# Perceiver kernel: a new order of TensorE, VectorE and ScalarE in the first stage, own PSUM banks per result, values computed once, expert weights loaded between tokens

## The chip, the cores and the metric

One core of a Trainium2 chip runs the whole program in one launch. The metric is the time on the device in microseconds (us). All data are float32; a float32 product appears in the trace as two matmul records.

## The reference

The input x has 64 sequences of 64 tokens with 256 features, the context 64 x 256 tokens with 256 features. Six residual blocks follow one another:

```python
x = x + L0_xattn(layernorm(x), ctx)   # own layernorm again, gamma, beta; 16 heads of 64; tanh(gate) on the result
x = x + L0_attn(layernorm(x))         # 16 heads of 16, one extra learned key and value; scores over a temperature
x = x + L0_ffn(layernorm(x))          # per group of 16 tokens, each of 64 experts takes its best token
x = x + L1_xattn(layernorm(x), ctx)   # 16 heads of 16, bias by relative position
x = x + L1_attn(layernorm(x))         # causal, keeps the best keys of each row only
x = x + L1_ffn(layernorm(x))          # one linear layer with scales and bias
```

In the first block every context token gets 1024 key and 1024 value features (w_kv is 256 x 2048). In the second block queries, keys and values come from one 256 x 768 matrix.

## The kernel before

The program has three stages. Stage A computes the first two blocks in 32 rounds, stage B the expert block in 4 chunks of 8 tiles of 128 tokens, stage C the last three blocks in 32 rounds. A round is 2 sequences of x (128 rows) with their 512 context rows. Between the stages x goes through DRAM.

Each engine has its own program, written out by hand, and the engines meet at counted semaphores only. Nothing plans the order: what a line of an engine's program waits for holds up everything behind it on that engine.

`round_a` (L717 for TensorE, L1357 for ScalarE, L1646 for VectorE) is software pipelined. In round r TensorE attends for round r and, between those steps, makes keys, values and queries of round r+1. The first call (r = -1, L953) only prepares, the last (L957) only attends. On TensorE a round is:

- `heads` (L835): for 8 pairs of heads, `scores(i)`, one key fill `keys(i)`, `transposed_probs(i-1)` and `outputs(i-2)`. VectorE takes the row maximum (L1708) and copies the transposed probabilities (L1715), ScalarE takes the exponentials (L1388) and copies the keys.
- Then, in the order of L934: value fills 0 to 7 of the next round, put between the transposition of the attention result (`rows`), `projection` (L857), the transposition of the normalized x of the second block (`own_x`), its queries and keys, its values (`own_values`, L879), its scores (L892, L896), the transposition of its probabilities (`own_probs`), the next round's x (`normal_x`), the second block's outputs (`own_outputs`, L916), the next queries, `own_rows`, the transposed context of round r+2 (L764), and `own_projection`.

PSUM has 8 banks. Four of them serve under names with a count each: bank 6, `left`, is emptied by ScalarE (`move`, L1369), bank 7, `right`, by VectorE; banks 4 and 5, `for_act` and `for_dve`, serve the second block, emptied by ScalarE and VectorE. `fill(side, ...)` (L727) waits until everything that was put into that bank before has been moved out. So two fills of `left` in a row have ScalarE's copy between them. Helpers `products` (L751) and `transposes` (L742) issue most of the matmuls, so most rows have one of these lines.

`own_values` computes the values of a sequence of 64 tokens twice, for partitions 0 to 63 and 64 to 127, since the outputs of the second block read them from both halves of the partitions: 8 products (16 records) of 64 columns of the weight side.

VectorE's order after the heads is at L1797: the second block's norm, a value copy, the key copy, a value copy, the whole norm of the next x (`normal_x`, two chained norms, L1691), then the second block's scores (L1761 to L1764), a value copy, its sums. The norms wait for GpSimd's power of -0.5 (L664, L668).

SyncE issues all DMAs from one queue. At the start (L532 to L555) it issues context and x of round 1, then the weights of stage C and 128 small copies of the bias table `rel` (L554), and only then enters its loop over rounds (L562): context of r+2, x of r+2, store of r. The load of x waits until VectorE has copied the x before it (L1694). At the start of stage B (L584 to L597) it issues the expert weights f1 and f2 (4 MB each) with the expert biases, and behind them the first tile of x. In each chunk the first tile is loaded after the chunk before has been stored.

Of the kernel before, what the change touches and what calls it, by code (L numbers as in the profile page):

```python
# [10 lines left out]
P = 128  # L11
D = 256
# [6 lines left out]
H = 16  # L19
# [26 lines left out]
GP = G // 2  # L46

# [19 lines left out]
def perceiver_kernel(nc, x, ctx, L0x, L0a, ffn, L1x, L1a, L1f, consts, out):  # L67
# [10 lines left out]
    with stack:  # L78
# [95 lines left out]
        y = A("y", [D])  # L174
        x_mid = A("x_mid", [D])
# [226 lines left out]
        left_made = pe_event(sem("a_left_made"), 17)  # L402
        left_moved = act_event(sem("a_left_moved"), 17)
        right_made = pe_event(sem("a_right_made"), 7)
        right_moved = dve_event(sem("a_right_moved"), 7)

        act_made = pe_event(sem("a_act_made"), 5)
        act_moved = act_event(sem("a_act_moved"), 5)
        dve_made = pe_event(sem("a_dve_made"), 4)
        dve_moved = dve_event(sem("a_dve_moved"), 4)  # L410
# [13 lines left out]
        o_ready = dve_event(sem("a_o_ready"), 1)  # L424
# [6 lines left out]
        dve1_step = dve_event(sem("a_dve1_step"), 10)  # L431
# [8 lines left out]
        for_act, for_dve = banks[:, 4, :], banks[:, 5, :]  # L440
# [14 lines left out]

        def check_counts(counts, attend, ahead, context_ahead):

            for side, event in (("left", left_made), ("right", right_made), ("act", act_made), ("dve", dve_made)):
                if side in counts and (ahead or side in ("act", "dve")):
                    expected = event.per * attend if side in ("act", "dve") else event.per - (not context_ahead)  # L460
                    assert counts[side] == expected, (side, counts)

        @block.sync
        def _(sp):
# [96 lines left out]

            with sp.Fori(0, ROUNDS - 2) as r:  # L562
                load_a_context(r + 2)
                load_a_x(r + 2)
                store_a(r)
            store_a(ROUNDS - 2)
            store_a(ROUNDS - 1)
# [16 lines left out]
            load_b(f1[:, :, :, :], ffn["f1"].rearrange("(h p) t s f -> p h (t s) f", p=P))  # L584
            for e in range(2):
                load_b(f2[e * F:(e + 1) * F, :, :],
                       ffn["f2"].rearrange("t (s e) f d -> e f (t s) d", e=2)[e])
                load_b(expert_bias[e * F:(e + 1) * F, :],
                       ffn["bias"].rearrange("t (s e) f -> e f (t s)", e=2)[e], allow_slow_non_contiguous=True)

            with sp.Fori(0, CHUNKS) as c:
                for i in range(CR):
                    if i >= 2:
                        sp.wait_ge(xnb_ready.sem, xnb_ready.at(c, i - 1))
                    elif i == 0:
                        sp.wait_ge(xnb_ready.sem, xnb_ready.at(c, 0))
                    load_xb(c, i)  # L597
                for i in range(CR):
# [11 lines left out]
                sp.dma_start(x_after_b[rows, :], xb_out[:, (CR - 1) % 2, :]).then_inc(xb_stored[(CR - 1) % 2].sem, 16)  # L610

# [38 lines left out]
        def _(pool):  # L650
# [20 lines left out]
            with pool.Fori(0, ROUNDS - 1) as r:  # L671
                self_a(r)
                cross_a(r + 1)
# [35 lines left out]
        def _(pe):  # L709
# [7 lines left out]
            def round_a(r, attend, ahead, context_ahead):  # L717

                counts = {"left": 0, "right": 0, "act": 0, "dve": 0}
                if not ahead:
                    counts.update(left=-1, right=-1)
                sides = {"left": (left, left_made, left_moved, r + 1), "right": (right, right_made, right_moved, r + 1),
                         "act": (for_act, act_made, act_moved, r), "dve": (for_dve, dve_made, dve_moved, r)}

                def fill(side, make):  # L727

                    bank, made, moved, n = sides[side]
                    pe.wait_ge(moved.sem, moved.at(n, counts[side]))  # L730
                    counts[side] += 1
                    make(bank).then_inc(made.sem, 1)

                def moved(side, back=0):

                    _, _, event, n = sides[side]
                    pe.wait_ge(event.sem, event.at(n, counts[side] - back))
# [20 lines left out]
                def context(n):  # L758

                    pe.wait_ge(a_ctx_loaded.sem, a_ctx_loaded.at(n, 16))  # L760
                    for h, side in enumerate(("left", "right")):
# [4 lines left out]
                        fill(side, make)  # L766
                    for side in ("left", "right"):
                        _, made, _, step = sides[side]
                        pe.wait_ge(made.sem, made.at(step, counts[side]))
                    pe.nop().then_inc(a_ctx_used.sem, 1)  # L770

                def keys(i):

                    if i == 0:
                        moved("left")
                        moved("right")
                    fill("left", products([(slice(0, 512), lambda h: wkv0[:, h, tile(i)], lambda h: cT[:, h, :])]))

                def values(i, side):

                    n = INNER + (i % 2) * 512
                    fill(side, products([(slice(0, 512), lambda h: cT[:, h, tile(i // 2)], lambda h: wkv0[:, h, n:n + 512])]))

                def normal_x():
                    pe.wait_ge(xn_ready.sem, xn_ready.at(r + 1, 1))
                    fill("left", transposes(xn, DH))

                def queries():
                    moved("left")
                    for g, side in enumerate(("left", "right")):  # L790
                        fill(side, products([(tile(i), lambda h, i=i: wq0[:, h, tile(4 * g + i)], lambda h: xnT[:, h, :])
                                             for i in range(4)]))


                def scores(i):
                    if i >= 2:
                        pe.wait_ge(probs_ready.sem, probs_ready.at(r, i - 1))
                    elif i == 0:
                        for side in ("left", "right"):
                            _, _, event, step = sides[side]  # L800
                            pe.wait_ge(event.sem, event.at(step, counts[side] - (side == "left" and ahead)))
                        pe.wait_ge(o1_ready.sem, o1_ready.at(r, 0))
# [9 lines left out]
                def transposed_probs(i):  # L812
                    pe.wait_ge(probs_ready.sem, probs_ready.at(r, i + 1))
                    if i >= 1:
                        pe.wait_ge(pT_ready.sem, pT_ready.at(r, i))
                    for hh in range(2):
# [4 lines left out]
                def outputs(i):  # L821
                    pe.wait_ge(pT_ready.sem, pT_ready.at(r, i + 1))
                    if i == 0:
                        moved("act")
                        moved("dve")
# [8 lines left out]

                def heads():  # L835
                    for i in range(IT + 2):
                        if attend and i < IT:
                            scores(i)
                        if ahead and i < IT:
                            keys(i)  # L840
# [1383 lines left out]
```

## Time and profile before

| | |
|---|---|
| runs | 5290.12, 5319.85, 5321.58 us (median 5319.85) |
| the profiled execution | 5285.83 us, its span 5284.0 us |
| mean granted clock of TensorE | 0.874 of 2.4 GHz |
| TensorE matmul busy | 4242.2 us, 80% of the span |
| VectorE busy | 3102.0 us, 59% |
| ScalarE busy | 1661.8 us, 31% |
| GpSimd busy | 127.9 us, 2% |

Stage A ends at about 2463 us, stage B at about 2890 us, the rest is stage C. A busy share is a mean over these three. The profile page cuts the span into 40 slices and gives one digit, in tenths, for each engine and slice:

```profile
PE   4799999999999999995787777777777777777774
DVE  1344443444434444343554688888888888888887
PEclk9899999999999999997998878887778777787776
DMA  3100000000000000002001000000000000000000
```

In slices 3 to 18 TensorE (PE) is busy nine tenths or more and VectorE (DVE) about four; from slice 24 on VectorE has eight tenths. In slice 19 TensorE's share falls to 5 while the DMA engines work.

### The profile page before, as it was taken

What the parts mean: (1) busy time and instruction counts of PE and PEld (TensorE: products, weight loads), DVE (VectorE), ACT (ScalarE), POOL (GpSimd) and SP (SyncE); (2) the same over time, 40 slices, a digit from 0 to 9 for tenths busy, and PEclk for the clock granted to TensorE, in tenths of its full rate; (3) what the DMA queues carried; (4) which work ended last, traced back from release to release, by engine and by line L of the source; (5) the groups of instructions that cost most, each with busy time, mean ns of one, the idle gap of its engine ahead of it and who ended that gap; (6) DMA issues with size and microseconds to landing.
All of it is one profiled execution on the core that took longest, in us unless ns stands there. A gap on an engine that the chain in (4) does not pass through costs nothing.

```text
span 5284.0 us, 101177 instructions
## 1 busy us (share of the span) xinstructions
PE 4242.2 (80%) x36706; PEld 2788.9 (53%) x36706; DVE 3102.0 (59%) x11013; ACT 1661.8 (31%) x4196; POOL 127.9 (2%) x234
## 2 busy tenths in 40 slices
PE   4799999999999999995787777777777777777774
PEld 2455555555555555553565455555555555555553
DVE  1344443444434444343554688888888888888887
ACT  1233233332333322331222333333333333333332
POOL 0000000000000000000000000000000000000000
PEclk9899999999999999997998878887778777787776
DMA  3100000000000000002001000000000000000000
GB/s 80 25 12 12 8 11 11 12 12 12 7 11 12 12 12 7 12 7 72 30 24 52 6 12 12 12 12 12 6 12 12 12 12 6 12 12 12 12 6 4
DMA packets 107394, 83.74 MB, mean 16 GB/s; under 512 B 33568, under 2 KB 106576, under 8 KB 106832
## 3 DMA queue, kind: packets, MB, share of 16 engines
q1 hardware_dynamic: 107344, 83.07, 5.5%
q8 instruction: 31, 0.51, 0.0%
q14 instruction: 19, 0.16, 0.0%
HBM read 70.44 MB, written 12.60 MB: 16 GB/s over the span
## 4 chain that ended last, share of the span: by engine, by line
issue 92%; PE 3%; POOL 2%; DVE 1%; SPq 1%; ACT 1%; DMA 0%; POOLq 0%; DVEq 0%; ACTq 0%
SPq L469 1%; PE banks L1101 1%; PE banks L751 1%; POOL rstd L664 0%; DMA avg_inv<-in_L_attn_variance_ema 0%; POOL c_rstd L691 0%; POOL rstd L668 0%; PE banks L984 0%; POOL rstd L687 0%; PE banks L1027 0%; PE banks L1053 0%; POOL b_rstd L680 0%; DVE z L2061 0%; PE banks L1093 0%; DVE low L2055 0%
## 5 line engine op out<-in xcount | busy, mean ns | idle before, releaser
L751 PE MATMUL banks<-cT,wkv 128*128 128x512 f32 x1024 | 514.7, 626 | 23.6 <-ACT kT L1369 22.6
L751 PE MATMUL banks<-wkv,cT 128*128 128x512 f32 x1024 | 479.8, 601 | 9.8 <-ACT oT L1369 7.7
L1715 DVE COPY probsT<-banks 128x512 f32<-128x512 f32 x256 | 177.1, 692 | 401.8 <-PE banks L818 401.7
L2061 DVE MATCH_REPLACE8 z<-low,z 128x64 f32<-128x64 f32 x2048 | 399.4, 209 | 0.0
L1388 ACT ACTIVATE probs<-banks,neg_max 128x256 f32<-128x256 f32 x512 | 238.3, 470 | 459.8 <-DVE neg_max L1708 459.8
L1369 ACT ACTIVATE v<-banks 128x512 f32<-128x512 f32 x192 | 114.7, 597 | 699.7 <-PE banks L751 536.1
L751 PEld LDWEIGHTS banks<-cT,wkv 128*128 128x128 f32 x1024 | 175.4, 191 | 254.6 <-issue 196.6
L1101 PE MATMUL banks<-ccT,wk 128*128 128x512 f32 x512 | 269.8, 664 | 25.5 <-ACT ccT L1504 25.1
L751 PEld LDWEIGHTS banks<-wkv,cT 128*128 128x128 f32 x1024 | 182.0, 190 | 177.8 <-issue 154.5
L2055 DVE MAX8 low<-z 128x8 f32<-128x64 f32 x2048 | 270.7, 210 | 0.0
L1525 ACT ACTIVATE probs<-probs,neg_max 128x256 f32<-128x256 f32 x512 | 253.0, 500 | 55.0 <-DVE neg_max L1968 55.0
L1708 DVE TENSOR_REDUCE neg_max<-banks 128x2 f32<-128x512 f32 x256 | 177.0, 692 | 144.1 <-PE banks L808 132.3
L1093 PE MATMUL banks<-ident,probs 128*128 128x128 f32 x1024 | 157.3, 303 | 122.2 <-ACT probs L1525 122.2
L1180 PEld LDWEIGHTS banks<-v,probs2T 128*64 128x64 f32 x4096 | 179.7, 180 | 69.5 <-issue 63.9
L1093 PEld LDWEIGHTS banks<-ident,probs 128*128 128x128 f32 x1024 | 123.8, 153 | 157.8 <-issue 144.8
L818 PEld LDWEIGHTS banks<-ident,probs 128*128 128x128 f32 x1024 | 125.2, 141 | 130.4 <-issue 118.2
L830 PE MATMUL banks<-v,probsT 128*64 128x64 f32 x4096 | 188.1, 231 | 3.9
L1093 PE MATMUL banks<-ident,qk_pad 128*128 128x128 f32 x256 | 54.1, 350 | 169.5 <-ACT qk3T L1504 169.5
L1180 PE MATMUL banks<-v,probs2T 128*64 128x16 f32 x4096 | 189.4, 240 | 0.0
L1966 DVE TENSOR_TENSOR probs<-banks,rel 128x1024 f32<-128x1024 f32 x128 | 156.5, 1223 | 41.3 <-PE banks L1159 28.4
L1504 ACT ACTIVATE probs2T<-banks 128x512 f32<-128x512 f32 x256 | 141.2, 595 | 116.8 <-PE banks L1093 116.7
L830 PEld LDWEIGHTS banks<-v,probsT 128*64 128x64 f32 x4096 | 152.7, 137 | 46.0 <-issue 37.7
(272 smaller groups left out, 7921.8 us busy)
## 6 DMA issues: line engine op xcount, KB each, us to landing
c_in<-in_ctx SPq DMA_DIRECT2D x32, 512.0 KB, 3.7
cc_in<-in_ctx SPq DMA_DIRECT2D x32, 512.0 KB, 3.7
x_in<-in_x SPq DMA_DIRECT2D x32, 128.0 KB, 2.0
x_after_a<-x_out SPq DMA_DIRECT2D x32, 128.0 KB, 1.7
f<-in_L_ffn_f SPq DMA_DIRECT2D x1, 4096.0 KB, 12.8
f<-in_L_ffn_f SPq DMA_DIRECT2D x2, 2048.0 KB, 22.4
xb_in<-x_after_a SPq DMA_DIRECT2D x32, 128.0 KB, 2.0
xnbT<-x_after_a SPq DMA_DIRECT2D x32, 128.0 KB, 2.1
```

Of the source, the lines that this page charges most:

```text
L751: last = pe.matmul(bank[:, cols], lhs(h), rhs(h), start=h == 0, stop=h == DH - 1)
L830: last = pe.matmul(o_ps[b * SQ:(b + 1) * SQ, cols], probsT[:, i % 2, hh, kk, b * SQ:(b + 1) * SQ], v[:, b * KT + kk, cols], start=kk == 0, ...
L1093: last = pe.transpose(bank[:, t * P:(t + 1) * P], src[:, (base + t) * P:(base + t + 1) * P], ident[:, :])
L1101: last = pe.matmul(bank[:, cols], lhs(h), rhs(h), start=h == 0, stop=h == DH - 1)
L1180: last = pe.matmul(o2_ps[b * SQ:(b + 1) * SQ, cols], probs2T[:, t % 2, j, kk, b * SQ:(b + 1) * SQ], v2[:, b * KT + kk, cols], start=kk == ...
L1388: last = act.activation(probs[:, i % 2, hh, :], s_ps[:, i % 2, hh, :], ACT.Exp, bias=neg_max[:, n:n + 1], accum_out=row_sum[:, n:n + 1])
L1525: last = act.activation(probs2[:, t % 2, j, :], probs2[:, t % 2, j, :], ACT.Exp, bias=neg_max2[:, t, j:j + 1], accum_out=row_sum2[:, t, j: ...
L1708: dve.tensor_reduce(neg_max[:, 2 * i:2 * i + 2], s_ps[:, i % 2], AX, ALU.max, negate=True).then_inc(max_ready.sem, 1)
L1715: dve.tensor_copy(probsT[:, i % 2].rearrange("p a b c -> p (a b c)"), pT_ps)\
L1966: dve.tensor_tensor(probs2[:, t % 2], s2_ps, rel[:, J * t:J * (t + 1), :], ALU.add).then_inc(s2_read.sem, 1)
L2055: last = dve.max(low8[:, h, :], z[:, h, :])
L2061: last = dve.match_replace(z[:, h, :], low8[:, h, :], z[:, h, :], DROPPED)
```

## The change

In stage A every result gets a bank and a semaphore of its own where one is free; `left` and `right` become one sequence of 22 fills, all moved out by ScalarE. Fills that alternate between the two banks wait for the fill before the last one (`back` = 1), those that stay in one bank for the last one. TensorE issues the scores of two head pairs ahead and keys after them; half of the attention result is normalized and transposed inside `heads`. VectorE computes the next x's norm in three parts between the heads, and copies x after the second block's norm. `own_values` computes each value once, and SyncE copies each half to the other partitions (`cross_values`, two DMAs of 64 KB a round). SyncE's order in a round becomes x, this copy, context, store; GpSimd's two norms change places. In stage B the weights are eight parts of 1 MB, one behind each tile of the first chunk, and the first two tiles of a chunk are loaded during the chunk before.

```diff
+        fill_made = pe_event(sem("a_fill_made"), 22, early=2)
+        fill_moved = act_event(sem("a_fill_moved"), 22, early=2)
...
+        rows_ps = banks[:, 0:2, :]
+        proj_ps = banks[:, 2, 0:D]
+        own_x_ps = banks[:, 3, 0:DH * P]
+        q1_ps, k1_ps = banks[:, 4, :], banks[:, 5, :]
...
+            def cross_values(r, count):
+                sp.wait_ge(fill_moved.sem, fill_moved.at(r + 1, count))
+                for b in range(BPR):
+                    sp.dma_start(v1[(1 - b) * SQ:(2 - b) * SQ, b, :], v1[b * SQ:(b + 1) * SQ, b, :]).then_inc(v1_crossed.sem, 16)
             with sp.Fori(0, ROUNDS - 2) as r:
+                load_a_x(r + 2)
+                cross_values(r, OWN_VALUES)
                 load_a_context(r + 2)
-                load_a_x(r + 2)
                 store_a(r)
...
+            def chunk_b(c, first, ahead):
+                for i in range(2, CR):
+                    sp.wait_ge(xnb_ready.sem, xnb_ready.at(c, i - 1))
                     load_xb(c, i)
+                    if first:
+                        load_weight(i)
+                if first:
+                    load_biases()
+                if ahead:
+                    for i in range(2):
+                        sp.wait_ge(xnb_ready.sem, xnb_ready.at(c, CR - 1 + i))
+                        load_xb(c + 1, i)
...
+            for i in range(2):
+                load_xb(0, i)
+                load_weight(i)
+            chunk_b(0, True, True)
...
+                def fill(bank, make, back):
+                    pe.wait_ge(fill_moved.sem, fill_moved.at(r + 1, filled[0] - back))
+                    filled[0] += 1
+                    make(bank).then_inc(fill_made.sem, 1)
...
+                    if attend:
+                        scores(0)
+                        scores(1)
+                    if ahead:
+                        keys(0)
+                    if attend:
+                        transposed_probs(0)
+                    for i in range(IT - 1):
+                        if attend and i + 2 < IT:
+                            scores(i + 2)
+                        if ahead:
+                            keys(i + 1)
+                        if attend:
+                            transposed_probs(i + 1)
+                            outputs(i)
+                    if attend:
+                        rows(0)
+                        outputs(IT - 1)
...
                 def own_values():
-                    def make(bank):
-                        for half in range(2):
-                            for b in range(BPR):
-                                for h in range(DH):
-                                    last = pe.matmul(bank[half * SQ:(half + 1) * SQ, b * D:(b + 1) * D],
-                                                     xn1T[:, h, b * SQ:(b + 1) * SQ], wv1[:, h, :], start=h == 0, stop=h == DH - 1)
-                        return last
-                    fill("act", make)
+                    fill(right, products([(slice(0, D), lambda h: xn1T[:, h, :], lambda h: wv1[:, h, :])]), 1 if ahead else 0)
...
+                steps = ((ahead, lambda: values(0, left, 0)), (attend, lambda: rows(1)), (attend, projection),
+                         (ahead, lambda: values(1, right)), (ahead, lambda: values(2, left)), (attend, own_x),
+                         (ahead, lambda: values(3, right)), (attend, own_queries_keys), (ahead, lambda: values(4, left)),
+                         (attend, own_values), (not attend, skipped), (attend, own_scores),
+                         (ahead, lambda: values(5, left)), (ahead, lambda: values(6, right)), (ahead, normal_x),
+                         (ahead, lambda: values(7, right)), (attend, own_probs), (ahead, lambda: queries(0, left, 1)),
+                         (attend, own_outputs), (ahead, lambda: queries(1, right, 1)), (attend, own_rows),
                          (context_ahead, lambda: context(r + 2)), (attend, own_projection))
```

ScalarE moves the fills in TensorE's order, with `own_exp` behind value fill 6 and ahead of `normal_x`. `own_outputs` on TensorE also waits for `v1_crossed`. VectorE's order becomes:

```diff
+                    head_max(0)
+                    head_max(1)
+                    for i in range(IT):
+                        move_probsT(i)
+                        if i + 2 < IT:
+                            head_max(i + 2)
+                        if ahead and i in (0, 2, 4):
+                            normal_x(i // 2)
+                        if i == IT - 3:
+                            normal_rows(0)
+                    normal_rows(1)
...
+                if attend:
+                    heads()
+                    cross_result()
+                    own_norm()
+                else:
+                    for part in range(3):
+                        normal_x(part)
+                if ahead:
+                    keep_x()
+                if attend:
+                    own_keys()
+                    own_scores()
+                    own_sums()
+                    own_outputs()
+                    own_result()
```

## Rows read from the trace of the kernel before

**Rows 1.** Windows, two stretches: length, busy by engine, granted clock, DMA share, GB/s.
```profile
215.40:2406.45 2191.05, 2006.93 (x16614) 1247.78 (x16613) 894.75 (x1769) 664.97 (x1739) 49.48 (x90) 0.98 0.04 11
...
2463.40:2500.60 37.20, 0.00 (x0) 0.00 (x0) 0.27 (x1) 0.00 (x0) 0.00 (x0) 0.50 0.95 235
```

**Rows 2.** Timeline of GpSimd, the second block's norm: start, duration, instruction, idle before.
```profile
405.64 0.55 POOL L668 TENSOR_TENSOR rstd<-var_eps,neg_half 128x1 f32<-128x1 f32 x1 [58.29 <-DVE var_eps L1749]
...
477.10 0.55 POOL L668 TENSOR_TENSOR rstd<-var_eps,neg_half 128x1 f32<-128x1 f32 x1 [58.30 <-DVE var_eps L1749]
```

**Rows 3.** Windows of 4 us late in the round after.
```profile
496.00:500.00 4.00, 2.73 (x77) 2.49 (x76) 2.71 (x8) 0.98 (x2) 0.00 (x0) 0.93 0.00 0
500.00:504.00 4.00, 4.00 (x25) 4.00 (x25) 0.32 (x1) 0.60 (x1) 0.00 (x0) 0.64 0.00 0
```

**Rows 4.** Timeline of TensorE from the projection to the next round's first scores.
```profile
399.96 3.69 PE L857 MATMUL banks<-wo,oT 128*128 128x256 f32 x16 [0.87 <-ACT v L1369]
...
403.49 3.60 PE L751 MATMUL banks<-wkv,cT 128*128 128x512 f32 x8
...
407.14 1.88 PE L751 MATMUL banks<-wkv,cT 128*128 128x512 f32 x4
...
408.86 3.73 PE L751 MATMUL banks<-xn1T,wqk_pad 128*128 128x128 f32 x32
...
412.43 1.88 PE L751 MATMUL banks<-wkv,cT 128*128 128x512 f32 x4
...
414.25 2.86 PE L879 MATMUL banks<-wv,xn1T 128*64 128x256 f32 x16
...
417.04 0.91 PE L892 MATMUL banks<-k1T,q1T 32*64 32x64 f32 x64
...
418.79 3.68 PE L751 MATMUL banks<-wkv,cT 128*128 128x512 f32 x8
...
424.09 1.09 PE L742 MATMUL banks<-ident,e 128*128 128x128 f32 x8 [1.61 <-ACT e L1408]
...
426.67 1.12 PE L916 MATMUL banks<-v,p1T 64*64 64x16 f32 x64 [1.27 <-DVE p1T L1774]
...
431.61 1.39 PE L764 MATMUL banks<-ident,c_in 128*128 128x128 f32 x8
...
434.42 0.66 PE L808 MATMUL banks<-kT,qT 64*64 64x256 f32 x8
```

**Rows 5.** VectorE and ScalarE in the same stretch.
```profile
403.69 0.42 DVE L1733 TENSOR_TENSOR y<-banks,bo 128x256 f32<-128x256 f32 x1 [6.11 <-PE banks L857]
...
406.23 0.42 DVE L1751 TENSOR_SCALAR xn<-x_mid,mean_var,rstd 128x256 f32<-128x256 f32 x1 [0.67 <-POOL rstd L668]
...
420.09 1.22 DVE L1761 TENSOR_REDUCE m<-banks 128x16 f32<-128x1024 f32 x1
...
420.79 0.60 ACT L1369 ACTIVATE v<-banks 128x512 f32<-128x512 f32 x1 [3.05 <-PE banks L751]
...
422.89 1.07 ACT L1408 ACTIVATE e<-e 128x1040 f32<-128x1040 f32 x1 [1.50 <-DVE e L1764]
```

**Rows 6.** Timeline of TensorE in the heads: the scores of two neighbouring pairs.
```profile
447.77 0.66 PE L808 MATMUL banks<-kT,qT 64*64 64x256 f32 x8
...
451.38 0.66 PE L808 MATMUL banks<-kT,qT 64*64 64x256 f32 x8
```

**Rows 7.** Timelines of SyncE's queue and of TensorE at the start.
```profile
103.32 0.35 SPq L530 DMA_DIRECT2D x_in<-in_x  x1
...
122.13 84.39 SPq L469 DMA_DIRECT2D rel<-rel_dram  x128
...
211.07 1.96 PE L764 MATMUL banks<-ident,c_in 128*128 128x128 f32 x8 [24.04 <-DMA c_in<-in_ctx]
```

**Rows 8.** Timeline of VectorE at the start of the first two chunks of stage B.
```profile
2500.60 0.43 DVE L1830 BATCH_NORM_STATS2 b_stats<-xb_in 128x6 f32<-128x256 f32 x1 [33.46 <-DMA xb_in<-x_after_a]
...
2598.44 0.43 DVE L1830 BATCH_NORM_STATS2 b_stats<-xb_in 128x6 f32<-128x256 f32 x1 [2.88 <-DMA xb_in<-x_after_a]
```

More of the change, by code:

```diff
@@ L717, in round_a @@
             def round_a(r, attend, ahead, context_ahead):
[L721 to L737, printed above, removed]
+                filled = [0 if attend and ahead else -2]
+                def fill(bank, make, back):
+                    pe.wait_ge(fill_moved.sem, fill_moved.at(r + 1, filled[0] - back))
+                    filled[0] += 1
+                    make(bank).then_inc(fill_made.sem, 1)
                 def transposes(src, n, base=0):
@@ L798, in scores @@
                     elif i == 0:
[L799 to L802, printed above, removed]
+                        pe.wait_ge(fill_moved.sem, fill_moved.at(r + 1, -2))
                     pe.nop().then_inc(quads_opened, 1)
@@ L833, in outputs, with rows @@
                     last.then_inc(o_made.sem, 1)
+                def rows(half):
+                    pe.wait_ge(o_ready.sem, o_ready.at(r, half + 1))
+                    transposes(o, 4, 4 * half)(rows_ps[:, half]).then_inc(rows_made.sem, 1)
                 def heads():
[L836 to L840, printed above, removed]
-                        if attend and 1 <= i <= IT:
-                            transposed_probs(i - 1)
-                        if attend and i >= 2:
-                            outputs(i - 2)
@@ L846, in rows @@
-                def rows():
-                    pe.wait_ge(o_ready.sem, o_ready.at(r, 1))
-                    fill("left", transposes(o, 4))
-                    fill("right", transposes(o, 4, 4))
-                def projection():
-                    moved("left")
-                    moved("right")
-                    def make(bank):
-                        for c in range(IT):
-                            last = pe.matmul(bank[:, 0:D], oT[:, c, :], wo0[:, c, :], start=c == 0, stop=c == IT - 1)
-                        return last
-                    fill("right", make)
+                    if attend:
+                        scores(0)
+                        scores(1)
@@ new lines, in round_a @@
+                steps = ((attend, lambda: rows(0)), (ahead, lambda: values(0, left)), (attend, lambda: rows(1)),
+                         (ahead, lambda: values(1, right)), (ahead, lambda: values(2, left)), (attend, own_x),
+                         (ahead, lambda: values(3, right)), (attend, own_queries), (ahead, lambda: values(4, left)),
+                         (attend, own_values), (not attend, skipped), (ahead, lambda: values(5, left)),
+                         (ahead, lambda: values(6, right)), (attend, own_exp), (ahead, normal_x),
+                         (ahead, lambda: values(7, right)), (attend, own_probs), (ahead, lambda: queries(0, left)),
+                         (ahead, lambda: queries(1, right)), (attend, own_rows), (context_ahead, context))
@@ L1432, in round_a @@
                         step()
[L1433 removed]
+                assert filled[0] == (fill_made.per - 2 * (not context_ahead) if ahead else -1)
             act.wait_ge(rel_made, 1)
```

350 lines of the change are left out of this document (174 added, 176 removed).

## The prediction

> **What bounds it now.** I read the slices of the page first, then windows by stage, then the timeline of a round. In 30 rounds of stage A TensorE is busy 2007 of 2191 us, VectorE 895, ScalarE 665 [rows 1]: TensorE's own order is the bound, a round takes 2191.05 / 30 = 73.04 us, and 184 / 30 = 6.1 us of it TensorE stands still. The timeline shows where: before the probabilities of the second block (1.61, for the exponential), before its outputs (1.27, for VectorE's copy), before the projection (0.87) [rows 4]; the others are found below. Right behind the two long waits the granted clock averages 0.93 and then 0.64 in windows of 4 us [rows 3], so part of the queries runs at 1.2 GHz instead of 2.4. A round without such a fall takes 477.10 - 405.64 = 71.46 us [rows 2]; the falls cost 73.04 - 71.46 = 1.58 us a round on average. At the start of A TensorE waits 24.04 us for a context that stands in SyncE's queue behind 84 us of bias copies, and at the start of B nothing computes for 37.2 us, with DMA busy at 235 GB/s [rows 1, 7, 8].
>
> **A round, step by step** (lengths are differences of starts [rows 4] unless said).
> - Heads: the order of work per pair stays, one key fill later. A pair takes 451.38 - 447.77 = 3.61 us without a wait [rows 6]: 8 x 3.61 = 28.9.
> - Eight value fills: one takes 1.72 (407.14 to 408.86) or 1.82 (412.43 to 414.25): 8 x 1.75 = 14.0.
> - Projection 3.53; own_x 403.49 to 407.14 less two fills, 0.2; queries and keys of the second block 3.57; scores 1.75 (417.04 to 418.79); outputs, next queries and o1's transposition 4.94 (426.67 to 431.61); context and own projection 2.81 (431.61 to 434.42). All stay.
> - Eight transpositions of e1 and two of x are 424.09 to 426.67 less the wait of 1.27, that is 1.3; the eight of `rows` I take as 0.9.
> - Values of the second block: 16 records in 2.79 (414.25 to 417.04) become 4 of 256 columns. The projection is 16 of 256 columns in 3.53, so 4 x 0.22 = 0.9; 1.9 saved.
>
> Work: 28.9 + 14.0 + 3.5 + 0.2 + 3.6 + 1.75 + 4.9 + 2.8 + 1.3 + 0.9 + 0.9 = 62.75.
>
> **Which waits are left.** A copy by ScalarE takes 0.60 [rows 5] and starts, by the rows, about 0.2 after the matmul.
> - `rows`, value fill 1 and the projection waited because `left` took fill after fill: 71.46 - 34.46 (399.96 to 434.42) = 37.0 from the scores to the projection, against 28.9 + 3.5 + 0.9 = 33.3 of work, so 3.7 of waiting and start-up. Half of `rows` now hides in the heads, the other half behind value fill 0, and its banks are its own. What comes late next is the second key fill, behind the first exponentials: 0.5.
> - Own_x needs the projection, then VectorE's chain from 403.69 to 406.65 [rows 5], 3.2 after the projection with both hand-overs. Fills 1 and 2 (3.5) cover it by 0.3. Without the cover each tenth late costs a tenth per round.
> - The exponential: VectorE now goes to the scores at once, for the norm of x (rows 4 and 5 show it reaching them 1.3 after TensorE began the next fill) has moved into the heads. Its passes take 422.89 - 420.09 = 2.8, the exponential 1.07. On ScalarE it stands behind the copy of fill 6: 3.5 + 0.2 + 0.6 + 1.1 = 5.4 after the scores. TensorE comes to it after fills 5, 6, x and 7: 6.1. Margin 0.7.
> - Fill 7 goes to the bank of fill 6 with only the transposed x between them: 0.2 + 0.6 - 0.2 = 0.6 of waiting, new.
> - Own_outputs now has 1.8 of query fill ahead of it, more than VectorE's copy needed (1.27 late without it). VectorE's sums come after that copy and must end before own_rows, 2.9 later; they are about as long as its pass over the scores, 2.8: free or a few tenths.
> - In the heads VectorE has two passes over 512 columns a pair, each about half of its 1.22 over 1024 [rows 5]: 1.2 of 3.61. A third of the next x's norm (one norm with two more passes is 2.96, 403.69 to 406.65; so some 1.3 of estimate) fits into a gap, three times.
> - `cross_values`: two issues of 0.35 each (as for x [rows 7]) and a landing that no row shows. Copies within SBUF aren't in this trace; I take some 2 us, bounded below by 0 and above by the 10 us between own_values and own_outputs, in which it is hidden. Queued behind it on SyncE is the context of r+2, needed 3 us after own_outputs; 13 us in all, of which its own landing takes an estimated 4. The x load ahead of it waits for `keep_x`, which comes earlier in the round.
>
> Round: 62.75 + 0.5 + 0.6 = 63.8. The falling clock I let go with its cause, the waits of 1.61 and 1.27. **Saved: (73.04 - 63.8) x 30 = 277 us.** Bounds: 66 a round (two more waits of a us) gives 211, 62.75 gives 309.
>
> **Start of A.** x of round 1 was issued at 103.32, since VectorE normalized x after its value copies [rows 7]; now this comes first, at about 66 by my estimate, and all of SyncE's queue moves forward by 37 us. TensorE's 24.0 go, round 0 gains 9.2, its preparation (fills on two banks, x ready early) about 5; but the copy of values in round 0 stands behind the bias rows, about 4 late. Sum 34, bounds 20 and 40.
>
> **Stage B.** The first tile is issued ahead of the weights; VectorE's 33.46 [rows 8] go. The same 8.7 MB at 235 GB/s (37.2 us [rows 1]) are 4.6 us a part; a tile of the first chunk takes about as long, so tiles 5 to 7 may come some 3 late: 30 saved, bounds 15 and 33. The biases now come last; if they end after the tiles (some 42 us), the difference counts. Three chunk starts lose their 2.88 [rows 8]: 8.6. In the last round of A 1.9 of values and about 1 of `rows` go: 3.
>
> **Sum.** 277 + 34 + 30 + 9 + 3 = 353. Against the profiled execution's own 5285.8 this is 4933; the median of the runs is 34 higher, which may stay. I predict **4950 us**, 4890 to 5000 as this case's own range.
>
> **Rivals.**
> 1. *The clock keeps falling.* For it: the fall came behind waits of 1.6 and 1.3, and some of 0.6 remain. Against: over the 30 rounds the granted clock is 0.98 [rows 1], and of the windows shown it falls only behind the two long waits. At today's 1.58 a round: 47 us less gain, 4950 + 47 = 4997. The Trainium skill, "TensorE: Matmul & The Clock Gate", section "A second HAM failure mode: psum-queue depth-cycling", speaks for this rival: it describes a kernel that cycled through PSUM banks, whose short idle times between groups of matmuls kept the clock oscillating. Rows 3 agree for the long waits; no row shows it for short ones. Chance 0.15.
> 2. *ScalarE's order becomes the pace.* It now empties all fills and the exponential, rows and query copies stand between them. If each of the 14 fills behind the heads finds its bank full, as in one bank, that is 0.2 + 0.6 less what lies between, say 0.65 x 14 = 9.1 a round: the rounds gain nothing, 4950 + 273 = 5223. With half, 5087. Against: ScalarE would be busy some 26 of 64 us (665 / 30 = 22.2 now [rows 1], and six copies of 0.6 more). The Trainium skill, same page, section "Architectural detail: the array is 16× 32×32, not 1× 128×128", says that ScalarE's queue is strictly first in, first out, so a copy behind a waiting exponential can't pass it; the timeline agrees in that no copy does. Chance 0.10.
> 3. *Weights still in front.* Tiles behind the 1 MB parts, and biases last, keep B's start slow: 30 us come back, 4980. Chance 0.04.
> 4. *Values cost as before.* If the four records take the time of 16, 1.9 x 30 = 57 come back: 5007. Rows 4 speak against it. Chance 0.02.
> 5. *Slower: SyncE's copy holds TensorE.* Place: own_outputs waits for `v1_crossed`, and the context, behind it in the queue, comes later still. It decides once the copy takes more than the 10 us of cover; to lose the whole gain and one per cent, it must make each round (353 + 53) / 30 = 13.5 us late, so take some 23 us: 5340 or more. For it: copies of 64 partitions into other partitions have no row, and 128 small copies took 84 us [rows 7]. Against: those are 0.66 each. Chance 0.03.
>
> **How the numbers follow.** My forecast has 0.66. Its range with rivals 1, 3 and 4 and the better half of 2 ends at about 5040; below, rounds at pure work and a start at its bound give 4890. One per cent (53 us) is what a measurement here can tell from no change. Faster by over 1%: all but rival 5 and the bad end of rival 2 with a lost start, 0.94. Same 0.03, slower 0.03.
>
> **What the new profile would show.** Rounds of about 64 us between two norms of the second block; own_values with 4 records in 0.9; no wait before the transposition of e1 and the outputs over 0.3; value fill 7 waiting 0.6; clock near 1.0 in all of A; the bias copies ending near 170 us; the first tile of B some 5 us after A's end. I am wrong if rounds stay over 67, if the clock falls in each round, or if TensorE waits for the value copies in the steady rounds.

## The result: 3% faster, and more than half of the gain lost in a stage that the change does not touch

The changed kernel takes **5146.81 us** (median of 4 runs, 5130.54 to 5156.31), the kernel before 5320.35 in the runs beside it: ratio 0.9705, 95% interval [0.9672, 0.9738]. I had forecast 4950 with a range from 4890 to 5040; the time lies 107 us above its upper end. The profiled execution has a span of 5143.4 us against 5284.0 before. These 140.6 us split by the first norm of each stage, from the timelines of GpSimd and VectorE:

| stretch | forecast of the gain | measured |
|---|---|---|
| start of A, to the first scores of round 1 (215.39 to 180.43) | 34 | 35 |
| 30 rounds, 73.04 to 63.67 each | 277 | 281 |
| last round, start of B (2500.60 to 2145.67 in all) | 33 | 39 |
| starts of B's later chunks, to the first norm of C (2899.34 to 2537.70 in all) | 9 | 6.7 |
| sum up to C | 353 | 361.6 |
| stage C | no term | -221.0 |

The first norm of C on GpSimd, before and changed, on which the last two lines rest:

```profile
2899.34 0.55 POOL L687 TENSOR_TENSOR rstd<-var_eps,neg_half 128x1 f32<-128x1 f32 x1 [9.99 <-DVE var_eps L1955]
```
```profile
2537.70 0.55 POOL L731 TENSOR_TENSOR rstd<-var_eps,neg_half 128x1 f32<-128x1 f32 x1 [9.97 <-DVE var_eps L2007]
```

**Stage A does what was forecast.** Windows of the changed kernel over 29 rounds of A and over the 30 rounds of C, then the same 30 rounds of C in the kernel before (columns as in [rows 1]):

```profile
218.35:2064.67 1846.32, 1814.51 (x15720) 1141.12 (x15719) 746.08 (x1595) 725.84 (x1886) 47.81 (x88) 1.00 0.05 14
2658.07:5068.12 2410.05, 1746.58 (x15392) 1189.93 (x15396) 1812.30 (x8100) 800.18 (x2034) 49.45 (x91) 0.75 0.03 10
```
```profile
3019.81:5208.75 2188.94, 1653.42 (x15392) 1138.74 (x15396) 1810.51 (x8100) 795.48 (x2034) 49.42 (x90) 0.78 0.03 11
```

In A TensorE is busy 1814.51 of 1846.32 us at a granted clock of 1.00, where it was 0.98 [rows 1]. In C a round takes 2410.05 / 30 = 80.34 us where it took 2188.94 / 30 = 72.96, with the same 15392 matmuls and 8100 instructions of VectorE.

A round of A, by GpSimd's norms of the second block (they answer to [rows 2]), then TensorE from the late value fills to the heads, and two pairs (they answer to [rows 4, 6]); the last column is the idle time before, and its releaser:

```profile
345.70 0.55 POOL L712 TENSOR_TENSOR rstd<-var_eps,neg_half 128x1 f32<-128x1 f32 x1 [23.26 <-DVE var_eps L1797]
409.38 0.55 POOL L712 TENSOR_TENSOR rstd<-var_eps,neg_half 128x1 f32<-128x1 f32 x1 [23.26 <-DVE var_eps L1797]
```
```profile
233.94 1.98 PE L783 MATMUL banks<-wkv,cT 128*128 128x512 f32 x4 [0.47 <-ACT v L1393]
235.76 1.04 PE L774 MATMUL banks<-ident,e 128*128 128x128 f32 x8
236.63 1.95 PE L783 MATMUL banks<-xnT,wq 128*128 128x128 f32 x16
238.51 1.12 PE L936 MATMUL banks<-v,p1T 64*64 64x16 f32 x64
...
247.45 0.66 PE L841 MATMUL banks<-ident,probs 128*128 128x128 f32 x4 [0.31 <-ACT probs L1419]
...
248.85 1.98 PE L783 MATMUL banks<-cT,wkv 128*128 128x512 f32 x4 [0.15 <-ACT kT L1393]
...
255.47 0.66 PE L829 MATMUL banks<-kT,qT 64*64 64x256 f32 x8
...
259.08 0.66 PE L829 MATMUL banks<-kT,qT 64*64 64x256 f32 x8
...
2073.17 1.03 PE L783 MATMUL banks<-wv,xn1T 128*128 128x256 f32 x4
2074.13 0.91 PE L914 MATMUL banks<-k1T,q1T 32*64 32x64 f32 x64
```

A round is 63.68 us. The three waits that are left sum to 0.93 us: value fill 7 (0.47), the first transpositions of probabilities, the second key fill. The transpositions of e1 (L774) and the outputs (L936) no longer wait, and own_values takes 2074.13 - 2073.17 = 0.96.

**Where the gain went.** VectorE at the end of one round of C and the start of the next, changed kernel, and then the group of that first instruction in the whole run, of the changed kernel and of the kernel before (count, busy and mean ns, idle before it):

```profile
3250.29 0.42 DVE L2152 TENSOR_TENSOR cx_out<-y,x 128x256 f32<-128x256 f32 x1
3257.02 1.22 DVE L2093 TENSOR_REDUCE keep_n<-dev 128x16 f32<-128x1024 f32 x1 [6.30 <-issue]
```
```profile
L2093 DVE TENSOR_REDUCE keep_n<-dev 128x16 f32<-128x1024 f32 x32 | 39.0, 1220 | 183.1 <-issue 183.1
```
```profile
L2041 DVE TENSOR_REDUCE keep_n<-dev 128x16 f32<-128x1024 f32 x32 | 39.0, 1219 | 1.7
```

Of the same two kernels, the queue of instructions in the page's part on DMA queues (packets, MB, share of 16 engines):

```profile
q14 instruction: 165, 1.35, 0.1%
```
```profile
q14 instruction: 19, 0.16, 0.0%
```

VectorE stands still for 6.30 us at the top of the loop, 29 times (the loop of 30 rounds branches back 29 times): 183.1 us, where it was 1.7. The releaser is "issue": nothing that the profile shows. The instruction reads `dev`, which ScalarE squares (L1602); that ended at 3249.77, 7.2 us earlier. The queue rows show what else is different: 165 packets of instructions (8192 bytes each) instead of 19, and 155 of them land in C: five in each of the 29 rounds that follow a branch back, and ten others. Those of this round start at 3251.7, 3255.3, 3257.7, 3276.6 and 3303.3.

### The profile page after: what moved, and what is told of

Its sections match the earlier page's. It is cut to its first block, busy times and chain, and to the rows that moved or that the text cites. A ratio compares the mean times of both kernels' runs of the same rounds, so it can differ in the third digit from the quotient of the medians.

```text
span 5143.4 us, 100130 instructions
## 1 busy us (share of the span) xinstructions
PE 4189.6 (81%) x36322; PEld 2765.7 (54%) x36322; DVE 2972.2 (58%) x10885; ACT 1758.6 (34%) x4420; POOL 128.0 (2%) x234
## 4 chain that ended last, share of the span: by engine, by line
issue 93%; PE 3%; POOL 2%; DVE 1%; SPq 1%; DMA 0%; ACT 0%; POOLq 0%; ACTq 0%; DVEq 0%
PE banks L1127 1%; SPq L483 1%; POOL rstd L708 1%; DMA avg_inv<-in_L_attn_variance_ema 0%; POOL c_rstd L735 0%; PE banks L1010 0%; POOL rstd L731 0%; PE banks L1053 0%; PE banks L1079 0%; POOL b_rstd L724 0%; PE banks L1119 0%; DVE z L2113 0%; DVE low L2107 0%; PE banks L1068 0%; ACT selT L1519 0%
## 5 line engine op out<-in xcount | busy, mean ns | idle before, releaser
L1393 ACT ACTIVATE v<-banks 128x512 f32<-128x512 f32 x256 | 152.9, 597 | 504.2 <-PE banks L783 504.2
L1127 PE MATMUL banks<-ccT,wk 128*128 128x512 f32 x512 | 299.3, 727 | 24.9 <-ACT ccT L1559 24.7
L1185 PE MATMUL banks<-k2T,q2T 32*64 32x256 f32 x2048 | 111.4, 498 | 194.2 <-DVE probs L2018 168.8
L1119 PE MATMUL banks<-ident,probs 128*128 128x128 f32 x1024 | 168.9, 318 | 122.3 <-ACT probs L1580 118.4
L1206 PEld LDWEIGHTS banks<-v,probs2T 128*64 128x64 f32 x4096 | 191.3, 189 | 70.9 <-issue 64.3
L1206 PE MATMUL banks<-v,probs2T 128*64 128x16 f32 x4096 | 201.1, 247 | 0.0
L1127 PEld LDWEIGHTS banks<-ccT,wk 128*128 128x128 f32 x512 | 107.5, 227 | 166.6 <-issue 129.3
L1393 ACT ACTIVATE kT<-banks 128x512 f32<-128x512 f32 x256 | 153.2, 598 | 124.9 <-PE banks L783 103.8
```

The source lines that it names most:

```text
L1119: last = pe.transpose(bank[:, t * P:(t + 1) * P], src[:, (base + t) * P:(base + t + 1) * P], ident[:, :])
L1127: last = pe.matmul(bank[:, cols], lhs(h), rhs(h), start=h == 0, stop=h == DH - 1)
L1206: last = pe.matmul(o2_ps[b * SQ:(b + 1) * SQ, cols], probs2T[:, t % 2, j, kk, b * SQ:(b + 1) * SQ], v2[:, b * KT + kk, cols], start=kk == ...
L1393: act.activation(dst, src, ACT.Copy, **how).then_inc(fill_moved.sem, 1)
```

## The experiments

An instruction of VectorE is 64 bytes (in the built program 1457 of them fill 93,248 bytes), so a packet holds 128. In the built programs VectorE's loop of C has 334 instructions; it begins at the 617th before and at the 608th after the change, since the new stage A has nine instructions fewer ahead of it. Theory P is that the place of the loop decides whether it is fetched anew each round. The edits are no-ops that VectorE runs once, outside of any loop.

**Ten no-ops between stages B and C of the changed kernel** (the first takes over a wait that was an instruction of its own, so that the loop moves by nine):

```diff
             dve.wait_ge(phase_b_done, 4)
+            for _ in range(10):
+                dve.engine_nop()
```

> The changed kernel with ten VectorE no-ops between stage B and stage C, nothing else. VectorE's loop of stage C then begins at the same place of its program as in the kernel before (nine instructions later than in the changed kernel). Theory P (place of the loop: the instructions of the loop are fetched again in every round): VectorE's 6.3 us without a cause at the top of each round of C are gone, a round takes 73.0 us as before instead of 80.3, the 150 or so packets of instructions in stage C fall to about 10, and the time falls by 221 us, from 5147 to about 4926. Theory D (the first instruction of the round waits for data or a semaphore that the new stages A and B have left in another state): ten no-ops change none of it, rounds stay at 80 and the time within 10 us of 5147. Theory C (TensorE's clock, 0.75 in stage C instead of 0.77, is the cause and not a follower): rounds stay at 80.

Measured: 4920.91 us (4898.70 to 4938.48), ratio to the kernel before 0.9328 [0.9253, 0.9402]; VectorE's group and the queue of instructions:

```profile
L2095 DVE TENSOR_REDUCE keep_n<-dev 128x16 f32<-128x1024 f32 x32 | 39.0, 1219 | 1.7
```
```profile
q14 instruction: 21, 0.16, 0.0%
```

The standing still is gone with the packets, and rounds of C take 72.19 us on average. Ten instructions that compute nothing give some 200 us by the ratios (0.9705 of the kernel before becomes 0.9328) and 226 by the medians, each beside its own runs of before. Theories D and C, described in the expectation, fall.

**119 no-ops at the start of the kernel before**, where VectorE waits for its first loads:

```diff
             for event in events["dve"]:
                 dve.sem_inc(event.sem, event.head)
+            for _ in range(119):
+                dve.engine_nop()
```

> The kernel before with 119 VectorE no-ops at the start of its program, where VectorE waits for the first loads; nothing else. Its loop of stage C then begins 119 instructions later, which is 9 instructions short of a block of 128 (8 KB of 64-byte instructions, the size of the packets of instructions in the trace), so with regard to blocks where the changed kernel has it. Theory P: rounds of C go from 73.0 to about 80, VectorE stands 6.3 us at the top of each, some 150 more packets of instructions appear, and the time rises by about 221 us, from 5320 to about 5541, without any part of the change. Theories D and C: nothing in data, semaphores or TensorE's work is touched, the time stays within 10 us of 5320.

Measured: 5515.12 us (5492.97 to 5538.25), ratio 1.0435 [1.0352, 1.0518]; the runs of before beside it have a median of 5281.89, so the loss is 233.

```profile
L2043 DVE TENSOR_REDUCE keep_n<-dev 128x16 f32<-128x1024 f32 x32 | 39.0, 1219 | 186.0 <-issue 185.9
```
```profile
q14 instruction: 165, 1.35, 0.1%
```

The kernel before, in no other way changed, loses in C what the changed kernel lost: 165 packets again, and 6.4 us a round.

**81 and 41 no-ops** at the place of the ten; the second was timed as well, beside the changed kernel on the same chip:

> As the first, with 81 no-ops instead of ten: the loop of stage C begins 80 instructions later than in the changed kernel. It has 334 instructions; by the first two theories of what its place does: if the engine holds four blocks of 128 and the block ahead counts, the loop touches four blocks again and every round fetches five: 6.3 us at the top of each round, rounds of about 80, time about 5147. If it holds two blocks of 256, the loop lies in two blocks as with ten no-ops: rounds of 73, about 4926 and a few us for the no-ops. If any no-ops before the loop help, whatever their number (they give some other engine time): 4926 too.

> As the first, with 41 no-ops: the loop begins 40 instructions later than in the changed kernel and, by the theory of four blocks of 128 with the one ahead, still lies in three blocks (it begins between 31 and 39 instructions into a block, and may begin up to 50 into one): no standing still at the top, rounds of 73, time about 4926. If only the very place of the kernel before is good, rounds of 80 and about 5147.

> The changed kernel itself, beside the next on the same chip, for a ratio between the two. By the fetches its rounds of C take about 80 us here too and its ratio to the kernel before is 0.97 as it was; if its loss in C came from the chip or the run it was seen on, it comes near the 0.933 of the ten no-ops.

> The changed kernel with 41 no-ops, timed: as good as ten no-ops, a ratio of 0.933 to the kernel before and some 220 us under the changed kernel; if the one look at it (4895 us) was better than ten for a reason of its own, 0.928 or less.

Measured: 4986.33 us with 81 and 4894.76 with 41 (one run each). Timed, 41 no-ops take 4932.02 us (4924.22 to 4939.07), 0.9330 [0.9289, 0.9372] of the kernel before, and the changed kernel 5151.23, 0.9727 [0.9681, 0.9773]: 219 us apart on one chip. So the loss belongs to the program, and 41 no-ops are as good as ten. VectorE with 81, the group in the whole run, and the end of one round with the start of the next:

```profile
L2095 DVE TENSOR_REDUCE keep_n<-dev 128x16 f32<-128x1024 f32 x32 | 39.0, 1220 | 76.1 <-issue 76.0
```
```profile
3281.72 0.43 DVE L2154 TENSOR_TENSOR cx_out<-y,x 128x256 f32<-128x256 f32 x1
3284.86 1.22 DVE L2095 TENSOR_REDUCE keep_n<-dev 128x16 f32<-128x1024 f32 x1 [2.71 <-issue]
```

With 81 no-ops the five packets a round are back (166 in all), but the standing still is 76.0 / 29 = 2.6 us, not the 6.3 that I expected. The table puts all six kernels together. Its places in a block follow if the edge of a block lies between the starts of the kernel before and of the changed one, which leaves each open by 8.

| kernel | loop begins at | place in its block | blocks it touches | idle at the top, us | round of C, us |
|---|---|---|---|---|---|
| before; changed + 10 | 617 | 0 to 8 | 3 | 0 | 72.96; 72.19 |
| changed; before + 119 | 608; 736 | 119 to 127 | 4 | 6.3; 6.4 | 80.34; 81.5 |
| changed + 41 | 648 | 31 to 39 | 3 | 0 | 71.98 (72.95 when timed) |
| changed + 81 | 688 | 71 to 79 | 4 | 2.6 | 74.95 |

One reading fits all rows: the engine keeps four blocks of 128 and fetches one ahead. A loop that touches three stays, with the one ahead; one that touches four pushes its own first block out, and each of the five comes anew every round. With three blocks kept and none fetched ahead, a loop in four would bring four packets a round, not five; with five kept it would stay. Two blocks of 256 do not fit: with their edge between the same two starts, the loop with 81 no-ops would lie in two and stay, and so would the one of the kernel before with 119.

The idle is longer where the loop begins at the end of a block, because two fetches are waited for there and not one. The trace shows it, for it also records VectorE's branches and register instructions, which the timelines leave out. In the 29 rounds of the changed kernel the loop's first instruction, on a register, runs 2.7 to 3.0 us after the branch back (at 3253.44 in the round above, behind the packet of 3251.7), and its second, the reduction, 3.5 to 4.0 us after the first (3257.02, behind the packet of 3255.3). So the edge of a block lies right behind the first instruction, and of the places in the table the upper end holds: 127, 8, 39 and 79. With 81 no-ops the first instruction is as late, but the second follows 0.1 us behind it, in the same block. Where the loop stays, the first runs 0.23 us after the branch.

The five experiments that follow were run once each, in 4966.74, 4984.11, 4999.24, 5087.79 and 5157.86 us in their order. These times also hold a stage C whose rounds differ between executions (last section), so each experiment is read in its own stage.

**Weights in front again**, in the kernel with ten no-ops:

```diff
-            for i in range(2):
-                load_xb(0, i)
-                load_weight(i)
-            chunk_b(0, True, True)
+            for n in range(CR):
+                load_weight(n)
+            load_biases()
+            for i in range(2):
+                load_xb(0, i)
+            chunk_b(0, False, True)
```

> The kernel of the first experiment (changed kernel with ten no-ops, 4921 us) with all of stage B's expert weights and biases issued ahead of the first two tiles; the tiles of the next chunks are still issued ahead. My term for the start of B (30 us of the sum, bounds 15 and 33): the first norm of B, 6.6 us after the last issue of stage A's output now, comes some 31 us later, chunk 0 takes 94 to 95 us instead of 97.5 as its later tiles no longer wait for weights, so the whole is 27 to 31 us longer. Rival (the weights only moved: what is saved at the start is paid back in chunk 0): the start of chunk 1 moves by under 10 us.

VectorE's last result of A and its first norm of B, with ten no-ops and then with the weights in front:

```profile
2143.50 0.42 DVE L1839 TENSOR_TENSOR x_out<-o,x_mid 128x256 f32<-128x256 f32 x1
2149.96 0.43 DVE L1882 BATCH_NORM_STATS2 b_stats<-xb_in 128x6 f32<-128x256 f32 x1 [0.32 <-DVE permT L1868]
```
```profile
2141.01 0.42 DVE L1841 TENSOR_TENSOR x_out<-o,x_mid 128x256 f32<-128x256 f32 x1
...
2180.44 0.43 DVE L1884 BATCH_NORM_STATS2 b_stats<-xb_in 128x6 f32<-128x256 f32 x1 [33.33 <-DMA xb_in<-x_after_a]
```

The first norm comes 39.43 - 6.46 = 33.0 us later. Chunk 1 begins 106.11 us after the end of A in the one and 134.67 in the other, so 28.6 stay: the term of 30 holds, 4.4 are paid back in chunk 0.

**Values twice again**, in the kernel with ten no-ops:

```diff
-                    fill(right, products([(slice(0, D), lambda h: xn1T[:, h, :], lambda h: wv1[:, h, :])]), ...)
+                    def make(bank):
+                        for half in range(2):
+                            for b in range(BPR):
+                                for h in range(DH):
+                                    last = pe.matmul(bank[half * SQ:(half + 1) * SQ, b * D:(b + 1) * D], ...)
+                        return last
+                    fill(right, make, ...)
...
-                    pe.wait_ge(v1_crossed.sem, v1_crossed.at(r, 32))
+                    pe.wait_ge(fill_moved.sem, fill_moved.at(r + 1, OWN_VALUES) if ahead else fill_moved.at(r + 1, -1))
...
-                cross_values(r, OWN_VALUES)
```

> The kernel of the first experiment with the values of the second block made by 16 matmuls in both halves of the bank, as in the kernel before, one copy by ScalarE, and without SyncE's copy across. TensorE's own order bounds a round: 16 records take 2.8 us where the four take 1.0, and the round goes from 63.67 to 65.5 us, 30 rounds 55 us. Rival (the time is hidden, as TensorE would wait at this place for the exponential or VectorE anyway): under 0.5 us a round; a second rival (SyncE's copy holds somebody up): rounds stay or get shorter.

```profile
1012.64 2.86 PE L905 MATMUL banks<-wv,xn1T 128*64 128x256 f32 x16
1015.43 0.91 PE L918 MATMUL banks<-k1T,q1T 32*64 32x64 f32 x64
```

2.79 us instead of 0.96, and the round goes from 63.66 to 65.59 (means of one trace each): 1.93 a round, 58 us in 30 rounds. What TensorE saves here is saved in full, and SyncE's copy across holds nobody.

**The exponential late**, in the kernel with ten no-ops, with three copies ahead of it; then with the outputs moved ahead of the first query fill; then with six copies:

```diff
                     act.wait_ge(s1_read.sem, s1_read.at(r, 1))
+                    for n in range(3):
+                        act.activation(late[n][:, :], e1[:, :], ACT.Copy)
                     act.activation(e1[:, :], e1[:, :], ACT.Exp).then_inc(e1_ready.sem, 1)
```

> The kernel of the first experiment with three copies of 128x1040 into tiles of their own, about 1.0 us each, on ScalarE ahead of the second block's exponential, in every round of A. The exponential ends 0.9 us before TensorE comes to it now, so TensorE gets back a wait of about 2.2 us in front of the transpositions of e1, of the kind that the kernel before had (1.61 and 1.27). If the clock falls behind such waits (the step in which I let the falls go with their cause), the granted clock of the 30 rounds falls below 1.00 and a round takes 0.8 to 1.6 us more than the wait: 66.7 to 67.5 instead of 63.67. If the falls had another cause that the change also removed, the clock stays 1.00 and the round takes 65.9.

> The kernel with the late exponential, and TensorE's outputs of the second block moved ahead of the first query fill, so that VectorE's copy of p1T is late for them as in the kernel before: TensorE waits about 1.8 us before the transpositions of e1 and, 1.1 us on, about 1.3 us before the outputs. A lone wait of 1.85 left the clock at 1.00 (65.74 us a round). If the clock falls behind the pair of waits, as the rows of before suggest, the granted clock of A goes below 1.00 and a round takes 65.74 + 1.3 + 0.8 to 1.6, so 67.8 to 68.6; if it does not, 1.00 and 67.0, and the cause of the falls of before stays open.

> As the late exponential, with six copies instead of three: one wait of about 4.8 us before the transpositions of e1 in each round. If the length of standing still is what brings the clock down, it falls and a round takes more than 65.74 + 2.9 = 68.7, by 0.8 or more; if a lone wait leaves it alone at this length too, 1.00 and 68.7.

Windows over 1650 us of A in the three traces, each followed by the waits of one round on TensorE's timeline:

```profile
350.00:2000.00 1650.00, 1576.22 (x13591) 986.91 (x13590) 643.88 (x1376) 699.33 (x1706) 41.22 (x75) 1.00 0.05 14
```
```profile
1024.26 1.09 PE L775 MATMUL banks<-ident,e 128*128 128x128 f32 x8 [1.85 <-ACT e L1460]
```
```profile
350.00:2000.00 1650.00, 1552.94 (x13031) 985.23 (x13030) 617.35 (x1321) 670.40 (x1634) 39.53 (x72) 0.97 0.05 13
```
```profile
1061.18 1.09 PE L775 MATMUL banks<-ident,e 128*128 128x128 f32 x8 [1.85 <-ACT e L1460]
...
1063.38 1.91 PE L937 MATMUL banks<-v,p1T 64*64 64x16 f32 x64 [1.11 <-DVE p1T L1821]
```
```profile
350.00:2000.00 1650.00, 1516.04 (x12655) 967.53 (x12653) 595.69 (x1277) 714.08 (x1648) 38.34 (x70) 0.96 0.04 13
```
```profile
1019.62 1.97 PE L775 MATMUL banks<-ident,e 128*128 128x128 f32 x8 [4.73 <-ACT e L1460]
```

A lone wait of 1.85 us in each round leaves the clock at 1.00, and a round takes 65.73. With a second wait of 1.11 right behind it the clock falls to 0.97 on average, and a round takes 68.51 (29 rounds): 1.7 more than the waits explain (65.73 + 1.11 = 66.84). With one wait of 4.73 it is 0.96 and 70.83, 2.2 more than 65.73 + 2.88 = 68.61. The falls do not come in every round: by the clock in the trace, 20 of the 29 rounds with two waits have one, and the nine without take 66.9, about what the waits explain. In the kernel before it was 18 of 29, and the others took 71.46 [rows 2]. So in this kernel a pair of waits like that of before [rows 4] is enough to bring falls like its falls [rows 3], and with the second wait gone there are none. Moving the outputs also changes the order of the fills; that was not tested apart from the wait. With three copies alone I had expected a fall, and there is none.

## Why the forecast was wrong, step by step

- **The sum** is the step that failed. It took 353 from the whole span as if stage C, whose code the change leaves alone, kept its 72.96 us a round. It lost 221: 183 of VectorE standing still for its instructions, and 38 more that come with it, TensorE's same matmuls being busy 1746.58 us at clock 0.75 instead of 1653.42 at 0.78 (how those 38 divide was not tested). None of my rivals had this, not even the slower one. With the loop put back the kernel takes 4920.91 us, inside my range and 29 under the forecast; the runs of before beside it were faster too, and by its ratio (0.9328 of 5320.35) it is 4963, 13 above the forecast. The Trainium skill, "Runtime: NRT & Kernel Launch", section "Instruction fetch mechanics", says that an engine holds two blocks of instructions and that a taken branch to a block that it no longer holds must wait for a DMA. The trace agrees in kind, and four blocks of 8 KB are the 32 KiB that the page gives in all; the blocks differ, 16 KiB there and 8 KB packets here, and it is with the blocks of 8 KB that the loop with 81 no-ops is fetched anew. Had I counted VectorE's instructions ahead of each loop, this would have been a rival with a place; its price, 6.3 us a round, no row of before shows.
- **Work of a round**, 62.75 and 1.1 of waits: measured 63.67 with 0.93 of waits. The waits are where I put them: 0.47 for value fill 7, 0.46 at the first pair. The exponential's margin was forecast as 0.7; it is 0.9 (it ends at 2081.16, TensorE comes at 2082.07).
- **Values of the second block**, 0.9: measured 0.96, and undone it costs 1.93 a round where I counted 1.9. Rival 4 is out.
- **The clock**: 1.00 in all steady rounds, so rival 1 is out. That I let the falls go with the pair of waits is borne out by the experiment that puts such a pair back.
- **ScalarE's order** (rival 2): no fill waits more than 0.47. ScalarE is busy 725.84 / 29 = 25 us of a round, 26 by my estimate.
- **The copy across** (rival 5): two issues of 1.1 us together, landing 2.0 us later; in steady rounds TensorE never waits for it. In round 0 the copy stands behind the bias rows and TensorE waits 7.61 us at the outputs, where I had 4. The bias copies (they end at 84.44 + 83.87 = 168.31), then TensorE's wait and its first scores of round 1:

```profile
84.44 83.87 SPq L483 DMA_DIRECT2D rel<-rel_dram  x128
```
```profile
172.02 1.90 PE L936 MATMUL banks<-v,p1T 64*64 64x16 f32 x64 [7.61 <-DMA v<-v]
...
180.43 1.09 PE L829 MATMUL banks<-kT,qT 64*64 64x256 f32 x16
```

- **The start of A**, 34: the bias copies end at 168.31 instead of 206.52 [rows 7], and the gain is 35. That the sum comes out is in part luck: the wait for the copy was 3.6 longer than I had it, so the other terms gave some 4 more than I counted; which of them is not separated.
- **The start of B**, 30: by the experiment 33.0 at the first norm and 28.6 at chunk 1. Rival 3 is out. Of the 39 in the table, 33 lie between VectorE's last result of A and its first norm of B (39.4 to 6.5 us) and 6 in the last round of A, where I had 3. For the starts of the three later chunks I counted 9: the first gives nothing, as VectorE's start of chunk 1 is 355.3 us earlier (2598.44 [rows 8] to 2243.14) and that of chunk 0 was already 354.9; the other two give about 3 each.

## What to carry to other kernels

Before you call a stage untouched, count the instructions ahead of each long loop on each engine in both versions: a loop that stays in one version can be fetched anew in every pass of the other, because code elsewhere is shorter (here by nine instructions). In the profile it shows as an idle "issue" in front of a loop's first instruction and as packets of instructions that grow with the passes; a few no-ops ahead of the loop try it in one run. And check a forecast by stage, not by the total: here the total was 197 us off, while every stage that the change touches was within 6.

## What the runs showed that I had not expected

- The place of one loop, moved by code that runs once, is worth 219 us in the changed kernel, by the pair timed on one chip, and 233 in the kernel before. Going from one round to the next costs 6.3 us with the loop's start at the end of a block, 2.6 in the middle of one, and nothing where it touches three blocks.
- Stage C has two lengths of round without any of this. With ten no-ops, two stretches of one execution:

```profile
2662.00:4095.00 1433.00, 1074.26 (x10272) 746.53 (x10272) 1205.75 (x5399) 533.66 (x1360) 32.84 (x60) 0.81 0.04 11
4168.00:4894.00 726.00, 523.43 (x4834) 361.99 (x4834) 591.82 (x2682) 245.26 (x624) 15.33 (x28) 0.75 0.03 9
```

  The first 21 rounds take 71.67 us at a granted clock of 0.81, the later ones some 73.4 at 0.75; the kernel before does the same from its ninth round on. The round at which this sets in differs between executions, which may be a part of why the runs of before lie between 5246 and 5324; that was not followed up. What brings it on stays open.
